# Three of six 3x3 convolutions computed with five 256-column products for each pair of columns, on columns stored odd first

## The diff under test

All levels are stored with their odd columns first and their even columns behind them (256 each); the host orders the input and the output so, and the position tables likewise. Convolutions 1, 3 and 5 do the same products as before, in six of 256 columns for each tile in place of three of 512. With weights a, b, c of one row of the kernel, convolutions 0, 2 and 4 compute b(x0 + x1) once into a PSUM pair of its own and add, for odd columns, (a - b) and c products, for even ones a and (c - b): five products of 256 columns for each tile. The sums of neighbouring columns are made by VectorE (input, and near tiles of levels 2 and 4) and GpSimd (far tiles of levels 2 and 4), the weight differences once by VectorE. ScalarE copies the shared sums out of PSUM with the bias, VectorE adds them to the two halves into the near tile, ScalarE applies the relu in place and copies to the far tile. Three pairs of banks are left for the sums. The last step's rows for the far tile go through DRAM by DMA, not through GpSimd, the output is formed in place in level 4's far tile, and the first loads and weights come in another order, some through ScalarE's queue.

```diff
...
@@ -31,15 +38,19 @@
 HIDDEN = 32
 EPS = 1e-6
 WIDTH = COLS + 2
+PLANE = COLS // 2
 TILES = 4
+
+SHARED = (0, 2, 4)
 
 TURNED = (0, 0, 1, 1, 0, 0, 1)
 NEAR = (3, 3, 3, 2, 2, 3)
-FAR = (5, 3, 4, 2, 4, 3)
-SUMS = 4
-ORING = 2
-
-KEPT = (None, 0, 0, 1, 1, 2)
+FAR = (5, 3, 4, 2, 5, 3)
+SUMS = 3
+PAIR_SUMS = 2
+NEAR_SUMS = {0: 2, 2: 3, 4: 2}
+
+ODD, EVEN = (PLANE + 1, 1, PLANE + 2), (0, PLANE + 1, 1)
 
 LAG = 3.0
 X_LAG = 1.3
@@ -65,7 +76,7 @@
             if best is None or (max(ready, now), -c) < best[:2]:
                 best = (max(ready, now), -c, c, k)
         start, _, c, k = best
-        now = start + (1.33 if c == CONVS - 1 else 1.0)
+        now = start + (0.83 if c in SHARED else 1.0) + (0.33 if c == CONVS - 1 else 0.0)
         ended[c, k] = now
         done[c] += 1
         jobs.append((c, k))
@@ -73,6 +84,7 @@
 
 
 JOBS = order()
+SHARED_TURNS = {job: n for n, job in enumerate(job for job in JOBS if job[0] in SHARED)}
 
 WARMING = 4
...
-        w_sb = sb("w_sb", [P, CONVS, 2, 2, 3, Q])
...
@@ -118,12 +130,14 @@
 
         nears = [sb(f"near{L}", [P, NEAR[L], 2, WIDTH]) for L in range(CONVS)]
         fars = [sb(f"far{L}", [P, FAR[L], 2, WIDTH]) for L in range(CONVS)]
-        kept = sb("kept", [P, 3, 2, WIDTH])
-        out_tile = sb("out_tile", [P, ORING, 2, COLS])
+        near_sums = {L: sb(f"near_sums{L}", [P, NEAR_SUMS[L], 2, PLANE]) for L in SHARED}
+        far_sums = {L: sb(f"far_sums{L}", [P, PAIR_SUMS, 2, PLANE]) for L in SHARED}
+        shared_sb = sb("shared_sb", [P, 2, 2, PLANE])
         hidden = sb("hidden", [P, TILES, COLS])
         magnitude = sb("magnitude", [P, 4])
         final_bias = sb("final_bias", [P, 1])
-        zeros = sb("zeros", [P, COLS])
+
+        kept = [None] + [nc.dram_tensor(f"kept{L}", (2, Q, 2, WIDTH), F32, kind="Internal").ap() for L in range(1, CONVS)]
 
         ps = ctx.enter_context(nc.psum_tensor("ps", [P, 8, COLS], F32))
 
...
@@ -159,6 +179,8 @@
         def sums(j):
             at = 2 * (j % SUMS)
             return ps[:, at:at + 2, :]
+
+        shared = ps[:, 2 * SUMS:2 * SUMS + 2, 0:PLANE]
...
+            def complete_last(L):
+
+                sp.wait_ge(kept_in[L], 48 if L % 2 else 64)
+                sp.wait_ge(far_made[L], STEPS)
+                for i, q in enumerate((quad(TURNED[L]), quad(2 + TURNED[L]))):
+                    sp.dma_start(far(L, STEPS - 1)[q, :, :], kept[L][i]).then_inc(last_in[L], 16)
+
+            def load_weights(c):
+                sp.dma_start(w_sb[c][:, 0:3, :, :, :], weights[:, c]).then_inc(weights_in[c], 16)
 
             load_near(0)
-            sp.dma_start(w_sb[:, 0, :, :, :, :], weights[:, 0]).then_inc(weights_in[0], 16)
             load_far(0)
-            sp.dma_start(small_sb[:, :], small).then_inc(small_in, 16)
             load_near(1)
             load_far(1)
-            sp.dma_start(w_sb[:, 1, :, :, :, :], weights[:, 1]).then_inc(weights_in[1], 16)
             load_near(2)
             load_far(2)
-            for c in range(2, CONVS):
-                sp.dma_start(w_sb[:, c, :, :, :, :], weights[:, c]).then_inc(weights_in[c], 16)
+            load_weights(1)
             load_far(3)
-            sp.dma_start(large_sb[:, :], large).then_inc(large_in, 16)
-            load_far(4)
             sp.wait_ge(padded, 1)
             for c, k in JOBS:
                 L = c + 1
                 if c == 0 and k + NEAR[0] < STEPS:
                     sp.wait_ge(conv_done[0], k + 1)
+                    if 0 in SHARED:
+                        sp.wait_ge(near_sums_made[0], k + 1)
                     load_near(k + NEAR[0])
+
+                if c == 0 and k == 0:
+                    load_far(4)
+                elif c == 0 and k < 3:
+                    load_weights(k + 1)
+                elif c == 1 and k == 1:
+                    sp.dma_start(large_sb[:, :], large).then_inc(large_in, 16)
+                elif c == 1 and 2 <= k < 4:
+                    load_weights(k + 2)
                 if L < CONVS and k == 0:
                     keep(L)
+                if L < CONVS and k == STEPS - 1:
+                    complete_last(L)
                 if c == 1 and k + FAR[0] < STEPS:
 
                     sp.wait_ge(conv_done[0], k + 1)
                     sp.wait_ge(near_made[2], k + 1)
+                    if 0 in SHARED:
+                        sp.wait_ge(far_sums_made[0], k + 1)
                     load_far(k + FAR[0])
                 if L == CONVS:
                     sp.wait_ge(near_made[L], k + 1)
-                    sp.dma_start(out[k], out_tile[:, k % ORING, :, :]).then_inc(out_stored[k % ORING], 16)
-            for i in range(ORING):
-                sp.wait_ge(out_stored[i], 16 * (STEPS // ORING))
+                    sp.dma_start(out[k], far(4, k)[:, :, 1:COLS + 1]).then_inc(out_stored[k % FAR[4]], 16)
+            for i in range(FAR[4]):
+                sp.wait_ge(out_stored[i], 16 * ((STEPS - 1 - i) // FAR[4] + 1))
 
         @block.tensor
...
@@ -235,42 +275,72 @@
             def wait_far(c, k):
                 if c == 0:
                     pe.wait_ge(x_far_in[k % FAR[0]], 16 * (k // FAR[0] + 1))
+                elif k == STEPS - 1:
+                    pe.wait_ge(last_in[c], 32)
                 else:
                     pe.wait_ge(next_made[c], k + 1)
+
+            def wait_banks(j, c, k):
+
+                if j >= SUMS:
+                    before, at = JOBS[j - SUMS]
+                    if before in SHARED:
+                        pe.wait_ge(added[before], at + 1)
+                    else:
+                        pe.wait_ge(near_made[before + 1], at + 1)
+                        if before % 2 == 0:
+                            pe.wait_ge(far_made[before + 1], at + 1)
+                if c in SHARED and SHARED_TURNS[c, k] > 0:
+                    pe.wait_ge(shared_read, SHARED_TURNS[c, k])
+
+            def columns(c):
+
+                if c not in SHARED:
+                    return [(i, ODD[i], 0) for i in range(3)] + [(i, EVEN[i], PLANE) for i in range(3)]
+                return [None, (4, ODD[0], 0), (2, ODD[2], 0), (0, EVEN[0], PLANE), (3, EVEN[2], PLANE)]
 
             def conv(j, c, k):
                 to, L = sums(j), c + 1
                 if k == 0:
                     pe.wait_ge(weights_in[c], 16)
-                if j >= SUMS:
-
-                    before, at = JOBS[j - SUMS]
-                    pe.wait_ge(near_made[before + 1], at + 1)
-                    if before % 2 == 0:
-                        pe.wait_ge(far_made[before + 1], at + 1)
+                    if c in SHARED:
+                        pe.wait_ge(weights_made[c], 1)
+                wait_banks(j, c, k)
                 if L == CONVS:
                     position(k, to)
-                for shift in range(3):
+                steps = columns(c)
+                for n, step in enumerate(steps):
                     for t in range(2):
-                        if shift == 0 and t == 0:
-                            wait_near(c, k)
-                        if shift == 0 and t == 1:
-                            wait_far(c, k)
-                        src = far(c, k) if t else near(c, k)
+                        if n == 0:
+                            (wait_far if t else wait_near)(c, k)
+                        if step is None:
+                            pe.wait_ge(far_sums_made[c] if t else near_sums_made[c], k + 1)
+                            src, first = near_sums[c][:, k % NEAR_SUMS[c], :, :], 0
+                            if t:
+                                src = far_sums[c][:, k % PAIR_SUMS, :, :]
+                            at, i, start, stop = None, 1, True, True
+                        else:
+                            i, first, at = step
+                            src = far(c, k) if t else near(c, k)
+                            start = L < CONVS and (n == 0 or steps[n - 1] is None or steps[n - 1][2] != at)
+                            stop = n == len(steps) - 1 or L < CONVS and steps[n + 1][2] != at
                         for f in range(TILES):
                             if parity(L, f) != t:
                                 continue
                             for h in range(2):
-                                w = w_sb[half(h), c, t, 1 if seam(c, k, h, f) else 0, shift, :]
-                                mm = pe.matmul(to[quad(f), h, :], w, src[half(h), f // 2, shift:shift + COLS],
-                                               start=(shift == 0 and L < CONVS), stop=(shift == 2))
+                                end = 1 if seam(c, k, h, f) else 0
+                                tile = shared[quad(f), h, :] if at is None else to[quad(f), h, at:at + PLANE]
+                                mm = pe.matmul(tile, w_sb[c][half(h), i, t, end, :],
+                                               src[half(h), f // 2, first:first + PLANE], start=start, stop=stop)
+                    if step is None:
+                        mm.then_inc(shared_done, 1)
```

(212 more changed lines are left out.)

## The program it belongs to

```python
def block(x, w1, b1, w2, b2):            # three times, x is (8, 16, 512, 512) float32
    h = relu(conv3x3_same(x, w1) + b1)   # NCHW, 16 channels in and out
    return conv3x3_same(h, w2) + b2 + x

# then a position bias from the distance of row q and column k
rel = tril(q - k)
nd = log(abs(c * rel) + 1) / (log(abs(c * max(rel.max(-1), threshold)) + 1) + 1e-6)
return x + (relu(nd * W1[0] + b1) @ W2 + b2)     # (512, 512, 32) @ (32, 16)
```

## Where the time went without the edit

| | us |
|---|---|
| median of 3 runs (range) | 560.84 (559.2 to 563.41) |
| the profiled execution | 557.62 |
| its span, slowest core | 555.8 |
| TensorE busy | 539.3 (97%) |
| TensorE weight loads busy | 339.2 (61%) |
| GpSimd busy | 364.8 (66%) |
| ScalarE busy | 277.7 (50%) |
| VectorE busy | 173.8 (31%) |
| DMA, mean | 98 GB/s |

### Profiler output for the unedited kernel

One profiled execution on the slowest core, in us unless ns is written; L12 is line 12 of the kernel. 1 busy time (PEld: TensorE's weight loads), 2 busy tenths in 40 slices (PEclk: granted clock), 3 DMA queues, 4 the chain that ended last, 5 costly groups with the idle time before them and its releaser, 6 DMA issues.

```text
span 555.8 us, 21242 instructions; the slowest of 8 cores (553.8 to 555.8 us)
## 1 busy us (share of the span) xinstructions
PE 539.3 (97%) x9792; PEld 339.2 (61%) x9792; DVE 173.8 (31%) x170; ACT 277.7 (50%) x324; POOL 364.8 (66%) x336
## 2 busy tenths in 40 slices
PE   7589999999999999999999999999999999999995
PEld 1223566666666666667766676767777677764451
DVE  0114323432332332332323323323323323342322
ACT  1334456446545446465464464454564554536563
POOL 0236587666668666686667666686666876787571
PEclk9978999999999999999999999999999999999999
DMA  7965243222332223322333223322233011111112
GB/s 216 309 166 174 63 150 98 79 78 78 116 116 78 78 78 116 116 95 100 113 118 116 78 76 117 115 79 78 78 116 116 2 41 40 40 41 40 78 40 114
DMA packets 24072, 54.73 MB, mean 98 GB/s; under 512 B 2064, under 2 KB 2832, under 8 KB 23984
## 3 DMA queue, kind: packets, MB, share of 16 engines
q1 hardware_dynamic: 23984, 53.38, 29.0%
HBM read 35.28 MB, written 16.78 MB: 94 GB/s over the span
## 4 chain that ended last, share of the span: by engine, by line
PE 93%; DMA 3%; SPq 2%; ACT 1%; issue 0%; DVE 0%; ACTq 0%
PE ps L265 88%; PE ps L225 5%; DMA near<-x 3%; ACT hidden L322 1%; SPq L169 1%; SPq L196 1%; SPq L166 0%; SPq L198 0%; DVE out_tile L397 0%; ACT near L333 0%; ACT far L338 0%; SPq L192 0%; SPq L189 0%; SPq L187 0%; ACTq L100 0%
## 5 line engine op out<-in xcount | busy, mean ns | idle before, releaser
L265 PE MATMUL ps<-far,w_sb 64*32 64x512 f32 x4608 | 500.1, 593 | 1.9 <-DMA far<-x 1.9
L265 PE MATMUL ps<-near,w_sb 64*32 64x512 f32 x4608 | 488.6, 593 | 7.5 <-DMA near<-x 6.6
L290 POOL COPY far<-near 32x1024 f32<-32x1024 f32 x310 | 353.7, 1141 | 178.9 <-ACT near L333 113.9
L265 PEld LDWEIGHTS ps<-near,w_sb 64*32 64x32 f32 x4608 | 200.9, 106 | 129.0 <-issue 73.4
L333 ACT ACTIVATE near<-ps,small_sb 128x1024 f32<-128x1024 f32 x96 | 107.0, 1114 | 255.0 <-PE ps L265 255.0
L265 PEld LDWEIGHTS ps<-far,w_sb 64*32 64x32 f32 x4608 | 172.1, 106 | 61.8 <-issue 32.9
L397 DVE SCALAR_TENSOR_TENSOR near<-ps,small_sb,far 128x1024 f32<-128x1024 f32 x64 | 82.2, 1284 | 244.3 <-PE ps L265 244.3
L338 ACT ACTIVATE far<-ps,small_sb 128x1024 f32<-128x1024 f32 x96 | 106.2, 1107 | 0.0
L322 ACT ACTIVATE hidden<-large_sb,small_sb 128x512 f32<-128x512 f32 (+40 forms) x128 | 74.1, 654 | 14.1 <-PE ps L225 14.1
L397 DVE SCALAR_TENSOR_TENSOR out_tile<-ps,final_bias,far 128x1024 f32<-128x1024 f32 x32 | 41.1, 1284 | 116.8 <-PE ps L265 116.8
L225 PE MATMUL ps<-hidden,large_sb 64*32 64x512 f32 x512 | 51.3, 589 | 1.2 <-ACT hidden L322 1.2
(11 more groups left out here) (14 smaller groups left out, 4.1 us busy)
## 6 DMA issues: line engine op xcount, KB each, us to landing
near<-x SPq DMA_DIRECT2D x32, 512.0 KB, 5.0
far<-x SPq DMA_DIRECT2D x32, 512.0 KB, 4.6
out<-out_tile SPq DMA_DIRECT2D x32, 512.0 KB, 2.6
w_sb<-weights SPq DMA_DIRECT2D x6, 192.0 KB, 10.8
kept<-near SPq DMA_DIRECT2D x14, 64.2 KB, 2.3
large_sb<-large SPq DMA_DIRECT2D x1, 527.0 KB, 14.6
kept<-near SPq DMA_DIRECT2D x3, 128.5 KB, 2.5
small_sb<-small SPq DMA_DIRECT2D x1, 6.0 KB, 7.4
```

What stands on the lines that cost most here:

```text
L265: mm = pe.matmul(to[quad(f), h, :], w, src[half(h), f // 2, shift:shift + COLS], start=(shift == 0 and L < CONVS), stop=(shift == 2))
L290: made = nc.gpsimd.tensor_copy(out=far(L, k)[q, :, 1:COLS + 1], in_=src[q, :, 1:COLS + 1])
```

## On the chip

Run time went up by 20.4%.

| | before | after |
|---|---|---|
| median, us (range) | 560.2 (559.2 to 563.4) | 674.1 (672.5 to 675.8) |
| ratio, 95% interval | | 1.204 (1.197 to 1.211) |
| span of the profiled execution | 555.8 | 672.1 |
| TensorE busy | 539.3 (97%) | 560.7 (83%) |
| VectorE busy | 173.8 (31%) | 493.2 (73%) |

What follows compares the result with a forecast made beforehand. The prediction took TensorE to bound the kernel: 561 us, less 41 us of matmul columns, plus 8 us for waits, first column sums and last rows by DMA, gives 528 us, range 512 to 562.

Steps and rivals of the forecast that it cites:

- A half round takes half: TensorE's convolutions: eight matmuls of 256 columns take half of a 0.427 us round, 0.2135 us, with weight loads hidden.
- the strongest way to slower: TensorE's weight loads: a third of each 106 ns load shows per half round, 0.25 us, about 597 us; slower 0.14.
- VectorE needs 11.7 us a step and fits: VectorE per step: six passes of 1.28, two copies of 0.7, four sums of about 0.65 us, 11.7 us, off the path.
- 14.9 us step: The changed kernel's predicted step, into which the work added on GpSimd, ScalarE and VectorE was to fit off the path.
- I add 5 us of waits: Waits added to the kernel's total because GpSimd's hand-on feeds TensorE and only three pairs of sum banks are left.
- GpSimd is nearly full and its hand-on is the danger: GpSimd per step: ten copies of 1.14 us and two sums of 1.1 us, 13.6 us; its hand-on feeds TensorE.
- The gain of 41 us: TensorE's path: convolutions at 451 us plus 27 us for positions, 478 in place of 519 us, removing 41 us.

## Looking back

### Why the prediction was wrong

**What set the time.** The main cause of the 674 us is a ring of VectorE and ScalarE, each in a fixed order of work: 16.0 us of VectorE without a break and 3.8 us in which it waits for ScalarE's read of the shared sums make a step of 19.8 us, where the kernel before needed 16.2 us of TensorE. (The shared sums are the products b(x0 + x1); ScalarE copies them out of PSUM, and VectorE adds them on.) Four corners show it. With the ring as it is, the kernel took 676 us with narrow matmuls everywhere and 672 us with wide ones in three convolutions. With the ring eased (ScalarE's read ahead of its hidden rows, and VectorE's column sums replaced by a reduction with one SBUF input) it took 553.5 us with the wide ones on the same chip; with narrow ones everywhere, on another chip, 623 us. So the ring costs about 120 us where nothing else holds, and instruction supply nothing as long as the ring is there.

**"A half round takes half."** Right: eight matmuls of 256 columns came every 0.2165 us, and weight loads stayed hidden. What the forecast had named as the strongest way to slower, a third of each weight load showing and 597 us, did not happen: slower was foreseen with a chance, but for another cause.

**"VectorE needs 11.7 us a step and fits."** This is the step that failed. The four column sums, put at 0.65 us each, took 1.44 us in the mean, and the two copies, put at 0.70 us, 1.31 us: 4 x 0.79 + 2 x 0.61 = 4.4 us more, 16 in all, more than the 14.9 us step that the forecast had to fit them in. The cause is a GpSimd instruction already under way. All 115 sums that began beside one took 1.51 to 1.75 us, the 13 others 0.68 to 0.69 us. With the sums replaced by a reduction with one SBUF input each took 0.67 us, and GpSimd's copies took 1,115 ns in the mean, not 1,236. For the copies the forecast used their time in the kernel before, where GpSimd worked beside nearly all of them too, but began with VectorE or after it (60 of 64): VectorE then took 0.70 us, and GpSimd's copy 1.59 and not 1.03 us. The change gave GpSimd a queue of work, so that it was under way first (57 of 64), and VectorE's copy took 1.44 us (median). The price had been read from a row, but it belonged to another order of the two engines. The Trainium skill, SBUF — State Buffer, section Who interferes with whom, says that a VectorE instruction with two SBUF inputs contends with a GpSimd instruction that reads SBUF, that copies can contend as well, and that a reduction never does; these runs agree, by the times just given.

**"I add 5 us of waits."** The second part of the failure. Engines' sums of busy time were compared with the step, and each looked under 15 us; the order between them was not followed. ScalarE's relu waits for VectorE's addition, the copy and 2.2 us of hidden rows stand behind it, and the read of the next shared sums behind these; VectorE's next addition waits for that read. This is 3.8 us in every step, over 100 us in the kernel, not 5. Moving only the hidden rows behind the read gave 637 us in place of 674.

**"GpSimd is nearly full and its hand-on is the danger."** (The hand-on is its copy of the next step's rows into the far tile.) Its sums took 1.31 us, not 1.1, and its copies 1.24, about 15 us a step by that count, yet it sat idle 190 us, most of it waiting for ScalarE. It was not what the step waited for; it did harm by making VectorE slower.

**What no step of the prediction had.** The change nearly doubles TensorE's instructions, 19,780 to 35,332, for fewer columns. The gain of 41 us would have failed for this alone: with the ring eased and all matmuls left narrow the kernel took 623 us. Apart from the ring, with the new layout and narrow matmuls but no shared product it took 631 us, and with 512-column matmuls in place of them, all else kept, 550 us (on another chip). With the narrow ones TensorE stood still at one place of each block of 256 instructions, a block arriving every 4.07 us where 3.46 us were needed, and it passed that place 1.2 to 1.8 us after a transfer of the instruction queue had ended, in the kernel before 3.5 to 6.2 us after. The Trainium skill, Advanced Engine Details and Errata, section ISA Cache, gives a cache line as 16 KB or 256 instructions; the 149 packets of 16 KB for 38,213 instructions agree. That the stops come from blocks arriving late is read from their place, their number and these times; the number of instructions was changed, but not the fetch by itself.

**Was the idea sound?** Only with both limits eased, and with parts of the computation left out, was TensorE busy throughout the steady part again, at about 14.9 us a step and not 16.2. Even then the whole (553.5 us, a single run) was only 0.4% below the kernel before. A longer fill gave back part of the gain: TensorE was idle 38 us of the span and not 16.5, 13.5 us of it between 60 and 130 us. Its busy time fell by 26 us, where the forecast had 41; no run splits that difference. Whether a complete kernel could reach this is not shown.

### What to carry to other kernels

Taking work from the busiest engine by giving it to others is costed in three sums: the busy time of each engine with durations seen under the same contention (here a VectorE sum with two SBUF inputs, or its copy, took about twice as long when GpSimd was already under way, so a duration is only good for the order of the two engines in which it was read), the ring that in-order engines form when each waits for the other within a step, and the instructions of the busiest engine per microsecond. Narrower matmuls for the same columns are not free even where the array streams them at full rate. When two limits lie close, easing one shows only the distance to the next; a square of four runs tells which one sets the time.

### What the runs showed of the hardware

- TensorE ran at 74 instructions per microsecond for a few microseconds, but in the run with narrow matmuls and no shared product it was fed only about 63 per microsecond for long (256 in 4.07 us); at 53 per microsecond (a block every 4.82 us) it had next to no such stops at one place of the block, at 38 none.
- A 16 KB transfer of the instruction queue took 0.9 to 1.6 us in that run, and TensorE of the slowest core passed the place 187 or 188 of a block at the earliest 1.2 us after one had ended.
- VectorE's sum of two 128x512 inputs took 0.68 us, or 1.52 us (median) when a GpSimd instruction was already under way; a reduction with one such input took 0.67 us beside GpSimd or not.
- VectorE's copy of 128x1024 took 0.70 us when GpSimd's copy began with it or after it, and GpSimd's then took 1.59 and not 1.03 us; when GpSimd's was under way first, VectorE's took 1.44 us (median).
